# A transformer block on eight cores: another start-up order for the first sequence, with an identity built from one-hot tables

## The chip, the cores and the metric

The kernel runs on all 8 cores of one Trainium2 chip. Every core takes 4 of the 32 sequences and holds its own copy of the weights; the cores don't exchange anything. The metric is the device time of the slowest core in microseconds (us), of which the profile accounts for the span from a core's first to its last instruction. Engines are named as in the profile: PE is TensorE (PEld its weight loads), DVE is VectorE, ACT is ScalarE, POOL is GpSimd, and SP is the engine that issues most DMAs.

## The reference

Each sequence `x` has 256 rows (tokens) of 128 numbers; there are 8 heads of 64.

```python
def _layernorm(x, axis=-1, eps=1e-05):
    m = jnp.mean(x, axis=axis, keepdims=True)
    v = jnp.var(x, axis=axis, keepdims=True)
    return (x - m) / jnp.sqrt(v + eps)

# attention, on layernorm(x)
qkv = jnp.einsum('bte,fe->btf', x, Wqkv)
q = q + pe[None, None]
k = k + pe[None, None]
scores = jnp.einsum('bhtd,bhsd->bhts', q, k) / jnp.sqrt(jnp.asarray(D, q.dtype))
scores = jnp.where(causal[None, None], scores, jnp.asarray(-jnp.inf, q.dtype))
probs = jax.nn.softmax(scores, axis=-1)
attn = jnp.einsum('bhts,bhsd->bhtd', probs, v)
out = jnp.einsum('btf,ef->bte', out, Wo)

# the block; ffn is three products with 128x128 matrices, then tanh(h + bias)
x = x + _layernorm(_L0_attn_ref(_layernorm(x, axis=-1), L0_attn_Wqkv, L0_attn_Wo), axis=-1)
x = x + _layernorm(_L0_ffn_ref(_layernorm(x, axis=-1), ...), axis=-1)
```

## The kernel before, in words

A core works on 4 sequences (`b` = 0 to 3) of two tiles of 128 rows (`t` = 0, 1). The heads go in pairs, so there are 16 units `u` (4 pairs in each of 4 sequences). One unit passes through a projection to q and k (`make_qk`, TensorE), adding the position table (`keep_qk`, VectorE), scores (`make_scores`), mask and row maximum (`row_max`, VectorE, the custom operation), exponentials (`exps`, ScalarE), scaling (`scale_probs`, mostly GpSimd), transposes, and the product with the values. Behind the four units of a sequence come the output product, its normalisation and the feed-forward part.

Each engine's program is written out by hand, as one list of calls. An engine goes through its list strictly in order and waits on semaphores, so a wait holds up all that stands behind it on that engine. The DMAs of SP and of ACT go out in the order of their lists as well.

x and the weights are split into a high part, rounded to the short float form that TensorE takes at full rate, and a low part, the rest. `round_w(i)` (ScalarE) makes the high part of the weights' piece `i`, `take_w_rest(i)` the low part (VectorE for piece 0, GpSimd for 1 to 3); `keep_x_hi(b)` and `keep_x_lo(b)` do this for the transposed x. A projection is six products: high with high, low weights with high x, high weights with low x, each for q and for k. Pieces 0 and 1 of the weights belong to the first two pairs, piece 2 to the other two, piece 3 to the values.

The start-up, which the change touches, runs thus for sequence 0:

- SP issues tile 0 of x, then weights piece 0, the position table `pe`, pieces 1 and 2, the mask, the second sequence (`load_x(1)`), piece 3 and the rest. ACT issues tile 1 of x, then the 128x128 identity (64 KB, L297 and L298).
- VectorE: statistics and moments of both tiles (L651, L661), eps (L645), mean subtracted (L667), and tile 0 scaled by rstd (L673). GpSimd makes rstd of both tiles as a power of -0.5 (L497). ScalarE scales tile 1 (L309).
- TensorE runs 19 products of zeros (`warm_up`, L953) from the start, transposes both tiles against the identity (`turn_x`, L964), runs 3 more products of zeros, and then `make_qk(0)`, `make_qk(1)`, `make_scores(0)`, `make_qk(2)`, `make_scores(1)`, `make_scores(2)`.
- ScalarE copies the transposed x as its high part (L313), VectorE takes the low part (L689), having made the low part of weights piece 0 just before (L592).
- VectorE then goes on with `keep_qk(0)` (L700), the statistics of sequence 1 (`stats_x(1)`, L628, which waits for `load_x(1)`), `keep_qk(1)`, the moments of sequence 1, `row_max(0)` (L712), `keep_qk(2)`.

Of the kernel before, what the change touches and what calls it, by code (L numbers as in the profile page):

```python
# [14 lines left out]
P = 128  # L15
# [23 lines left out]
X_HI_BY = ("act", "dve", "act", "dve")  # L39
# [7 lines left out]
    "x": ("dve", "pool", "pool", "dve"),  # L47
# [17 lines left out]
def share(by, i):  # L65

    return by[:i + 1].count(by[i])


def constants(T, D):  # L70
# [6 lines left out]
    return np.ascontiguousarray(pe_t), np.ascontiguousarray(causal), np.eye(P, dtype=np.float32)  # L77


def build_block(nc, x, w_qkv_t, w_o_t, w_ffn, bias, out, H):  # L80
# [13 lines left out]
    pe_np, mask_np, ident_np = constants(T, D)  # L94
    pe_dram = nc.inline_tensor(pe_np, name="pe_table").ap()
    mask_dram = nc.inline_tensor(mask_np, name="causal_mask").ap()
    ident_dram = nc.inline_tensor(ident_np, name="identity").ap()
# [4 lines left out]
    with ExitStack() as ctx:  # L102
# [24 lines left out]
        ident = sb("ident", [P, P])  # L127
# [3 lines left out]
        def each(name, shape, dt=F32, n=B):  # L131
# [17 lines left out]
        ident_in, pe_in, mask_in, wo_in, ffn_in, bias_in = (  # L149
            sem(n) for n in ("ident_in", "pe_in", "mask_in", "wo_in", "ffn_in", "bias_in"))  # L150
# [26 lines left out]
        x_first_summed = sem("x_first_summed")  # L177
        x_first_centered, x_first_normed_dve, x_first_normed_act, x_pool_centered, ffn_pool_centered = (
            sem(n) for n in ("x_first_centered", "x_first_normed_dve", "x_first_normed_act", "x_pool_centered", "ffn_pool_centered"))
# [88 lines left out]
        def _(sp):  # L268
# [7 lines left out]
            load_w(0)  # L276
            sp.dma_start(pe[:, :], pe_dram).then_inc(pe_in, 16)
            load_w(1)
# [17 lines left out]
        def _(act):  # L296
            act.dma_start(x_in[0][:, 1, :], x_dram[:, 0, 1, :]).then_inc(x_first_loaded[1], 16)  # L297
            act.dma_start(ident[:, :], ident_dram).then_inc(ident_in, 16)  # L298
# [6 lines left out]

            def norm_x_first():
                act.wait_ge(x_first_centered, 1)
                act.wait_ge(norms["x"]["rstd_made"], 1)
                nc.scalar.mul(xn[0][:, 1, :], xn[0][:, 1, :], rstd_of("x", 0, 1)).then_inc(x_first_normed_act, 1)  # L309
# [77 lines left out]
            def add_eps(name, b, t=None):  # L387
                n = norms[name]
                if name == "attn":
                    act.wait_ge(squares_summed, part(b, t) + 1)  # L390
                else:
                    act.wait_ge(n["moments_taken"], part(b, t) + 1)
# [3 lines left out]
            norm_x_first()  # L396
            round_w(0)
            keep_x_hi(0)
# [73 lines left out]
        def _(pool):  # L472
# [5 lines left out]

            def take_w_rest(i):
# [4 lines left out]
            def add_eps(name, b, t=None):  # L484
# [3 lines left out]
                else:  # L488
                    pool.wait_ge(n["moments_taken"], part(b, t) + 1)
# [9 lines left out]

            def norm_x(b):  # L500
                n = norms["x"]
                pool.wait_ge(n["rstd_made"], b + 1)
# [760 lines left out]
```

## Time and profile before

| | us |
|---|---|
| time, median of 2 runs | 78.06 (78.03 to 78.1) |
| the profiled execution's own time | 78.0 |
| span of its longest core (core 3) | 75.9 |
| spans of the 8 cores | 75.0 to 75.9 |

The page of the profile was taken on core 5 (span 75.7); the rows below are of core 3 where nothing else is said. Start times count from the core's first instruction. A row of the timeline has the start, the length, engine, line, operation, output and input, count, and in brackets how long the engine stood idle before it and what ended that. Lengths of products overlap, since they are pipelined: the pace is read from a row that groups several. A DMA's time runs from its issue to its landing, when its semaphore has counted fully.

### The profile page before, as it was taken

To read this page: it belongs to the slowest core of one execution; us is meant where nothing else is said; L and a number is where in the kernel's file an instruction comes from. 1 tells how busy PE (TensorE), PEld (TensorE's weight loads), DVE (VectorE), ACT (ScalarE), POOL (GpSimd) and SP (SyncE) were. 2 spreads that over 40 slices of the span, in tenths; PEclk is the share of its full clock that TensorE was granted. 3 is DMA by queue.
4 is the path that set the end of the run, shared out by engine and by line. 5 is a ranking of instruction groups with operands and counts; after the bars stand their busy time and mean duration, and the time that the engine had idled before them with its cause. 6 is when DMAs were issued, how large, how long until landed. Compare 5 with 4: busy or idle time off the path is not lost.

```text
span 75.7 us, 2116 instructions; the slowest of 8 cores (75.0 to 75.9 us)
## 1 busy us (share of the span) xinstructions
PE 67.0 (88%) x690; PEld 55.9 (74%) x690; DVE 61.3 (81%) x280; ACT 55.8 (74%) x214; POOL 43.6 (58%) x71
## 2 busy tenths in 40 slices
PE   4998878999999999999999999999999999986100
PEld 3755766979899879988887987997789977873000
DVE  0444499999999999998967959998887898779970
ACT  1634338999999699697938899799969978246720
POOL 3043569974919999830695009338925764664740
PEclk9999999999999999999999999999999999999855
DMA  0849960000000000000000000000000000211003
GB/s 9 218 75 297 296 196 17 4 9 0 4 0 0 0 9 0 0 0 0 4 9 0 0 0 9 4 0 0 0 13 0 0 0 0 69 31 38 0 23 116
DMA packets 4042, 2.75 MB, mean 36 GB/s; under 512 B 320, under 2 KB 3776, under 8 KB 4032
## 3 DMA queue, kind: packets, MB, share of 16 engines
q1 hardware_dynamic: 3600, 2.43, 11.1%
q10 hardware_dynamic: 432, 0.20, 0.9%
q8 instruction: 5, 0.08, 0.5%
q14 instruction: 5, 0.04, 0.2%
HBM read 2.10 MB, written 0.52 MB: 35 GB/s over the span
## 4 chain that ended last, share of the span: by engine, by line
PE 65%; DVE 13%; DMA 7%; SPq 3%; ACT 3%; issue 2%; POOL 2%; DVEq 0%
PE banks L997 15%; PE banks L1020 11%; PE banks L1034 7%; DMA x_in<-in_x 7%; PE banks L1008 7%; PE banks L975 4%; PE banks L976 4%; PE banks L980 4%; PE banks L988 3%; PE banks L990 2%; PE banks L989 2%; ACT pt L349 2%; DVE ffn_stats L628 2%; SPq L273 2%; DVE ffn L773 1%
## 5 line engine op out<-in xcount | busy, mean ns | idle before, releaser
L331 ACT ACTIVATE probs<-banks,neg_max 128x256 f32<-128x256 f32 (+1 forms) x64 | 26.2, 437 | 2.0 <-DVE neg_max L712 1.8
L537 POOL TENSOR_TENSOR probs<-probs,inv_sum 128x512 f32<-128x512 f32 (+1 forms) x26 | 20.9, 826 | 6.7 <-DVE inv_sum L718 6.7
L712 DVE CUSTOM_DVE_ANT_0 banks<-banks,mask 128x256 f32<-128x256 f32 (+1 forms) x64 | 20.8, 388 | 1.2 <-PE banks L997 1.0
L997 PE MATMUL banks<-qk 64*128 64x256 f32 (+1 forms) x128 | 14.4, 345 | 0.4 <-DVE qk L700 0.4
L349 ACT COPY pt<-banks 128x512 f32<-128x512 f32 (+1 forms) x26 | 11.3, 503 | 4.2 <-PE banks L1008 4.2
L331 ACT ACTIVATION_READ_ACCUMULATOR probs<-banks,neg_max 128x1 f32 x64 | 14.2, 221 | 0.0
L997 PEld LDWEIGHTS banks<-qk 64*128 64x128 f32 x128 | 11.0, 186 | 3.0 <-DVE qk L700 0.6
L1020 PE MATMUL banks<-pt,vals 128*64 128x256 f32 (+1 forms) x128 | 11.7, 331 | 0.0
L700 DVE TENSOR_TENSOR qk<-banks,pe 128x512 f32<-128x512 f32 x16 | 10.8, 678 | 1.1 <-PE banks L980 1.0
L1020 PEld LDWEIGHTS banks<-pt,vals 128*64 128x64 f32 x128 | 8.0, 137 | 2.8
L975 PE MATMUL banks<-xt_hi,w_hi 128*128 128x256 f32 x32 | 8.9, 301 | 0.9 <-POOL w_lo L481 0.9
L712 DVE DVE_READ_ACCUMULATOR2_ANT neg_max<- 128x1 f32 x64 | 9.0, 141 | 0.0
L976 PE MATMUL banks<-xt_hi,w_lo 128*128 128x256 f32 x32 | 8.2, 279 | 0.0
L1008 PE MATMUL banks<-ident,probs 64*128 64x64 f32 x192 | 7.9, 223 | 0.0
L1008 PEld LDWEIGHTS banks<-ident,probs 64*128 64x128 f32 x192 | 7.2, 138 | 0.5 <-issue 0.4
L975 PEld LDWEIGHTS banks<-xt_hi,w_hi 128*128 128x128 f32 x32 | 6.0, 188 | 1.9 <-issue 1.2
L980 PE MATMUL banks<-xt_lo,w_hi 128*128 128x256 f32 x32 | 6.3, 277 | 0.0
L976 PEld LDWEIGHTS banks<-xt_hi,w_lo 128*128 128x128 f32 x32 | 6.0, 189 | 0.2
L1034 PE MATMUL banks<-wo,heads_t 128*128 128x128 f32 x48 | 6.0, 277 | 0.0
L953 PE MATMUL banks<-warm 128*128 128x256 bf16 x22 | 5.1, 419 | 1.0 <-POOL warm L473 1.0
L1034 PEld LDWEIGHTS banks<-wo,heads_t 128*128 128x128 f32 x48 | 5.6, 192 | 0.2 <-issue 0.2
L497 POOL TENSOR_TENSOR x_rstd<-x_var_eps,half_power 128x2 f32<-128x2 f32 x4 | 2.9, 718 | 4.6 <-DVE x_var_eps L645 4.4
(94 smaller groups left out, 119.1 us busy)
## 6 DMA issues: line engine op xcount, KB each, us to landing
w_raw<-in_w_qkv_t SPq DMA_DIRECT2D x2, 256.0 KB, 5.5
x_in<-in_x SPq DMA_DIRECT2D x3, 128.0 KB, 5.7
out_x<-x SPq DMA_DIRECT2D x3, 128.0 KB, 2.0
w_raw<-in_w_qkv_t SPq DMA_DIRECT2D x2, 128.0 KB, 3.4
wo<-in_w_o_t SPq DMA_DIRECT2D x1, 256.0 KB, 6.0
w_ffn_sb<-in_w_ffn SPq DMA_DIRECT2D x1, 192.0 KB, 5.8
pe<-pe_table SPq DMA_DIRECT2D x1, 128.0 KB, 4.3
x_in<-in_x SPq DMA_DIRECT2D x1, 64.0 KB, 2.1
```

Of the source, the lines that this page charges most:

```text
L331: ins = nc.scalar.activation(some[:, h, lo:hi], scores_place(u, h)[:, lo:hi], ACT.Exp, bias=neg_max[:, u, i:i + 1], scale=-1.0, accum_out= ...
L349: ins = nc.scalar.copy(to, source)
L537: ins = nc.gpsimd.tensor_tensor(some, some, inv, ALU.mult)
L700: nc.vector.tensor_tensor(qk[u][:, :, :], qk_place(u).rearrange("p (a t) -> p a t", a=2), pe[:, :].unsqueeze(1).to_broadcast([P, 2, T]), A ...
L712: ins = nc.vector.tensor_tensor_reduce(some, some, mask[:, t * P:2 * P], -SCALE, HIGHEST, ALU.add, ALU.min, neg_max[:, u, i:i + 1])
L975: mm(to, w_hi[:, f], xt_hi[b][:, :], start=(a == 0), stop=False, skip_group_check=True)
L976: mm(to, w_lo[:, f], xt_hi[b][:, :], start=False, stop=False, skip_group_check=True)
L980: ins = mm(to, w_hi[:, f], xt_lo[b][:, :], start=False, stop=True, skip_group_check=True)
L997: ins = mm(scores_place(u, h)[:, at:at + keys], qk[u][r, 0, q_lo:q_lo + P], qk[u][r, 1, 0:keys], start=(at == 0), stop=True, skip_group_ch ...
L1008: ins = nc.tensor.transpose(turned_place(u, f)[:, n * D:(n + 1) * D], some[r, h, lo:lo + P], ident[r, r])
L1020: ins = mm(to[h * D:(h + 1) * D, :], vals[b][:, s, f:f + D], rhs[slot][:, h, :], start=(s == 0), stop=(s == 1))
L1034: ins = mm(attn_place(b, t), heads_t[b][:, p, columns(t)], wo[:, p, :], start=(p == 0), stop=(p == PAIRS - 1))
```

## The change

- ACT issues first a new table of one-hot columns (128 rows of 24 numbers, 12 KB), then tile 1 of x. The identity is no longer loaded; GpSimd builds it as a product of two broadcast parts of the table (`make_ident`), ahead of the first rstd.
- SP issues pieces 0 and 1 of the weights, then `pe`.
- VectorE takes statistics, moments and eps of tile 0, then of tile 1, then normalises each tile in one operation. GpSimd makes rstd tile by tile. ScalarE has no part in the first normalisation.
- VectorE makes the high part of the first x as well, and the low part of weights piece 0 comes behind both parts of x.
- In every projection the products with the low weights come last, and their wait stands right ahead of them.
- TensorE runs 16 products of zeros at the start in place of 19, 2 between the two transposes, and 4 between projections 0 and 1.

The diff, cut to its core:

```diff
-X_HI_BY = ("act", "dve", "act", "dve")
+X_HI_BY = ("dve", "dve", "act", "dve")
...
             load_w(0)
+            load_w(1)
             sp.dma_start(pe[:, :], pe_dram).then_inc(pe_in, 16)
-            load_w(1)
...
+            act.dma_start(one_hots[:, :], one_hots_dram).then_inc(one_hots_in, 16)
             act.dma_start(x_in[0][:, 1, :], x_dram[:, 0, 1, :]).then_inc(x_first_loaded[1], 16)
-            act.dma_start(ident[:, :], ident_dram).then_inc(ident_in, 16)
...
-            norm_x_first()
             round_w(0)
-            keep_x_hi(0)
...
+            def make_ident():
+                pool.wait_ge(one_hots_in, 16)
+                nc.gpsimd.tensor_tensor(ident[:, :].rearrange("p (i j) -> p i j", j=16), one_hots[:, 0:8].unsqueeze(2).to_broadcast([P, 8, 16]),
+                                        one_hots[:, 8:24].unsqueeze(1).to_broadcast([P, 8, 16]), ALU.mult).then_inc(ident_made, 1)
...
+            def make_first_rstd(t):
+                n, one = norms["x"], slice(t, t + 1)
+                pool.wait_ge(x_first_eps, t + 1)
+                nc.gpsimd.tensor_tensor(n["rstd"][:, 0, one], n["var_eps"][:, 0, one], half_power[:, one], ALU.pow).then_inc(x_first_rstd, 1)
...
-            make_rstd("x", 0)
+            make_ident()
+            make_first_rstd(0)
+            make_first_rstd(1)
             take_w_rest(1)
...
+            def take_first_moments(t):
                 n = norms["x"]
+                dve.wait_ge(x_first_loaded[t], 16)
+                nc.vector.bn_stats(n["stats"][:, 0, t, :], x_in[0][:, t, :]).then_inc(x_first_summed, 1)
...
+            def norm_first(t):
+                dve.wait_ge(x_first_rstd, t + 1)
+                nc.vector.tensor_scalar(xn[0][:, t, :], x_in[0][:, t, :], mean_of("x", 0, t), rstd_of("x", 0, t),
+                                        ALU.subtract, ALU.mult).then_inc(x_first_normed, 1)
...
                 for a in range(2):
                     f, to = qk_columns(p, a), qk_place(u)[:, a * T:(a + 1) * T]
-                    ins = mm(to, w_hi[:, f], xt_lo[b][:, :], start=False, stop=True, skip_group_check=True)
+                    ins = mm(to, w_lo[:, f], xt_hi[b][:, :], start=False, stop=True, skip_group_check=True)
...
-            warm_up(19, 6)
+            warm_up(16, 6)
             turn_x(0)
             warm_up(3, 6)
             make_qk(0)
+            warm_up(4, 6)
             make_qk(1)
```

VectorE's list at the start of the program, before (`x_first_loaded0` and `1` are the landings of the two tiles):

```order
L651 BN_STATS x_stats<-x_in 128x6 [waits x_first_loaded0]
L651 BN_STATS x_stats<-x_in 128x6 [waits x_first_loaded1]
L661 BN_AGGR x_moments<-x_stats 128x2 [waits x_first_summed] x2
L645 TENSOR_SCALAR x_var_eps<-x_moments 128x2 [waits x_moments_taken]
L667 TENSOR_SCALAR xn<-x_in,x_moments 128x128 [waits x_moments_taken]
L667 TENSOR_SCALAR xn<-x_in,x_moments 128x128
L673 TENSOR_SCALAR xn<-xn,x_rstd 128x128 [waits x_rstd_made,x_first_centered]
L592 TENSOR_TENSOR w_lo<-w_raw,w_hi 128x256 [waits w_hi_made]
L689 TENSOR_TENSOR xt_lo<-banks,xt_hi 128x256 [waits x_hi_kept_by_act]
L700 TENSOR_TENSOR qk<-banks,pe 128x512 [waits qk_made,pe_in]
L628 BN_STATS x_stats<-x_in 128x6 [waits x_loaded1]
```

The same piece of VectorE's list now:

```order
L659 BN_STATS x_stats<-x_in 128x6 [waits x_first_loaded0]
L661 BN_AGGR x_moments<-x_stats 128x2 [waits x_first_summed]
L664 TENSOR_SCALAR x_var_eps<-x_moments 128x1 [waits x_first_moments]
L659 BN_STATS x_stats<-x_in 128x6 [waits x_first_loaded1]
L661 BN_AGGR x_moments<-x_stats 128x2 [waits x_first_summed]
L664 TENSOR_SCALAR x_var_eps<-x_moments 128x1 [waits x_first_moments]
L668 TENSOR_SCALAR xn<-x_in,x_moments,x_rstd 128x128 [waits x_first_rstd] x2
L684 CAST xt_hi<-banks 128x256 [waits x_turned]
L688 TENSOR_TENSOR xt_lo<-banks,xt_hi 128x256 [waits x_hi_kept_by_dve]
L601 TENSOR_TENSOR w_lo<-w_raw,w_hi 128x256 [waits w_hi_made]
L699 TENSOR_TENSOR qk<-banks,pe 128x512 [waits qk_made,pe_in]
L637 BN_STATS x_stats<-x_in 128x6 [waits x_loaded1]
```

Both normalisations now stand behind the wait for tile 1, the high part of x has come over from ScalarE, and the low part of the weights has moved behind the low part of x.

TensorE's list from the transposes through projection 0 to the first product of projection 1, before:

```order
L964 MATMUL banks<-ident,xn 128x128 [waits x_first_normed_dve,ident_in]
L964 MATMUL banks<-ident,xn 128x128 [waits x_first_normed_act]
L953 MATMUL banks<-warm 128x256 x3
L975 MATMUL banks<-xt_hi,w_hi 128x256 [waits w_lo_made_by_dve,x_hi_kept_by_act]
L976 MATMUL banks<-xt_hi,w_lo 128x256
L975 MATMUL banks<-xt_hi,w_hi 128x256
L976 MATMUL banks<-xt_hi,w_lo 128x256
L980 MATMUL banks<-xt_lo,w_hi 128x256 [waits x_lo_kept]
L980 MATMUL banks<-xt_lo,w_hi 128x256
L975 MATMUL banks<-xt_hi,w_hi 128x256 [waits w_lo_made_by_pool,x_hi_kept_by_act]
```

And now:

```order
L964 MATMUL banks<-ident,xn 128x128 [waits x_first_normed,ident_made]
L952 MATMUL banks<-warm 128x256 x2
L964 MATMUL banks<-ident,xn 128x128 [waits x_first_normed]
L952 MATMUL banks<-warm 128x256 x3
L975 MATMUL banks<-xt_hi,w_hi 128x256 [waits w_hi_made,x_hi_kept_by_dve]
L975 MATMUL banks<-xt_hi,w_hi 128x256
L979 MATMUL banks<-xt_lo,w_hi 128x256 [waits x_lo_kept]
L979 MATMUL banks<-xt_lo,w_hi 128x256
L984 MATMUL banks<-xt_hi,w_lo 128x256 [waits w_lo_made_by_dve]
L984 MATMUL banks<-xt_hi,w_lo 128x256
L952 MATMUL banks<-warm 128x256 x4
L975 MATMUL banks<-xt_hi,w_hi 128x256 [waits w_hi_made,x_hi_kept_by_dve]
```

The wait for the low weights has moved from the first product of a projection to its fifth, and fillers stand between the transposes and between the projections.

## Rows read from the trace of the kernel before

**Rows 1.** Cores: span and mean granted clock of TensorE.
```profile
core 0: 75.3 us, clock 0.965
...
core 3: 75.9 us, clock 0.967
```

**Rows 2.** Windows, core 3: length, busy PE, PEld, DVE, ACT, POOL, clock, DMA share, GB/s.
```profile
20.00:70.00 50.00, 49.20 (x571) 42.21 (x569) 44.23 (x202) 41.39 (x166) 29.90 (x45) 1.00 0.02 7
```

**Rows 3.** Chain of waits of core 3, from its front: start, length, what.
```profile
3.53 5.91 DMA x_in<-in_x
...
12.56 0.92 PE banks L997 x8
```

**Rows 4.** Timeline of core 3, the start-up.
```profile
0.75 0.41 ACTq L297 DMA_DIRECT2D x_in<-in_x  x1
...
1.00 4.24 PE L953 MATMUL banks<-warm 128*128 128x256 bf16 x19 [1.00 <-POOL warm L473]
...
1.19 0.45 ACTq L298 DMA_DIRECT2D ident<-identity  x1
...
3.36 0.49 DVE L651 BATCH_NORM_STATS2 x_stats<-x_in 128x6 f32<-128x128 f32 x2 [3.36 <-DMA x_in<-in_x]
...
4.42 0.79 POOL L497 TENSOR_TENSOR x_rstd<-x_var_eps,half_power 128x2 f32<-128x2 f32 x1 [3.27 <-DVE x_var_eps L645]
...
5.33 0.29 DVE L673 TENSOR_SCALAR xn<-xn,x_rstd 128x128 f32<-128x128 f32 x1 [0.67 <-POOL x_rstd L497]
...
5.76 0.50 PE L964 MATMUL banks<-ident,xn 128*128 128x128 f32 x2 [0.53 <-DVE xn L673]
...
6.04 0.43 DVE L592 TENSOR_TENSOR w_lo<-w_raw,w_hi 128x256 fp32r<-128x256 f32 x1 [0.43 <-ACT w_hi L304]
...
6.30 0.37 ACT L313 CAST xt_hi<-banks 128x256 fp32r<-128x256 f32 x1 [0.29 <-PE banks L964]
...
6.71 0.42 DVE L689 TENSOR_TENSOR xt_lo<-banks,xt_hi 128x256 fp32r<-128x256 f32 x1 [0.24 <-ACT xt_hi L313]
...
8.06 0.36 PE L975 MATMUL banks<-xt_hi,w_hi 128*128 128x256 f32 x1 [0.37 <-POOL w_lo L481]
...
8.92 0.92 PE L997 MATMUL banks<-qk 64*128 64x256 f32 x8
...
10.61 0.41 DVE L712 CUSTOM_DVE_ANT_0 banks<-banks,mask 128x256 f32<-128x256 f32 x1
```

**Rows 5.** Timeline of core 0: its first row maximum.
```profile
9.92 0.43 DVE L712 CUSTOM_DVE_ANT_0 banks<-banks,mask 128x256 f32<-128x256 f32 x1
```

**Rows 6.** Windows of core 3, as in rows 2: two half microseconds of the start.
```profile
3.50:4.00 0.50, 0.50 (x5) 0.34 (x3) 0.50 (x4) 0.00 (x0) 0.00 (x0) 1.00 0.26 16
...
9.00:9.50 0.50, 0.50 (x6) 0.46 (x8) 0.04 (x1) 0.00 (x0) 0.50 (x1) 1.00 1.03 328
```

**Rows 7.** DMA issues of core 3: count, KB each, us from issue to landing.
```profile
x_in<-in_x ACTq DMA_DIRECT2D x1, 64.0 KB, 2.8
ident<-identity ACTq DMA_DIRECT2D x1, 64.0 KB, 4.2
```

**Rows 8.** DMA issues of core 0.
```profile
ident<-identity ACTq DMA_DIRECT2D x1, 64.0 KB, 4.4
```

**Rows 9.** DMA issues of core 5.
```profile
ident<-identity ACTq DMA_DIRECT2D x1, 64.0 KB, 2.6
```

**Rows 10.** Groups of instructions of core 3: busy us, mean ns of one, idle before.
```profile
L497 POOL TENSOR_TENSOR attn_rstd<-attn_var_eps,half_power 128x1 f32<-128x1 f32 x2 | 1.3, 627 | 0.7 <-DVE attn_var_eps L645 0.6
...
L784 DVE TENSOR_SCALAR ffn_n<-ffn_th,ffn_moments,ffn_rstd 128x128 f32<-128x128 f32 x4 | 1.2, 343 | 0.4 <-POOL ffn_rstd L497 0.4
...
L685 DVE CAST xt_hi<-banks 128x256 fp32r<-128x256 f32 x2 | 0.8, 420 | 0.0
...
L511 POOL TENSOR_TENSOR w_ffn_sb<-w_ffn_sb,w_first_mean 128x128 f32<-128x128 f32 x1 | 0.4, 399 | 0.0
```

**Rows 11.** Timeline of core 6: the first product of its projection 0.
```profile
6.48 0.58 PE L975 MATMUL banks<-xt_hi,w_hi 128*128 128x256 f32 x1
```

More of the change, by code:

```diff
@@ L46 @@
 EPS_BY = {
-    "x": ("dve", "pool", "pool", "dve"),
+    "x": ("none", "pool", "pool", "dve"),
     "attn": ("pool", "pool", "dve", "dve", "dve"),
@@ L488, in add_eps @@
                 else:
-                    pool.wait_ge(n["moments_taken"], part(b, t) + 1)
+                    pool.wait_ge(n["moments_taken"], part(b, t) + (0 if name == "x" else 1))
                 var, to = variances(name, b, t)
@@ L655, in stats_x @@
                 stats("x", b, None, x_in[b])
-            def take_moments_x_first():
-                n = norms["x"]
-                for t in range(TT):
-                    dve.wait_ge(x_first_summed, t + 1)
-                    ins = nc.vector.bn_aggr(n["moments"][:, 0, t, :], n["stats"][:, 0, t, :])
-                ins.then_inc(n["moments_taken"], 1)
-            def center_x_first():
-                dve.wait_ge(norms["x"]["moments_taken"], 1)
-                for t in range(TT):
-                    ins = nc.vector.tensor_scalar(xn[0][:, t, :], x_in[0][:, t, :], mean_of("x", 0, t), None, ALU.subtract)
-                ins.then_inc(x_first_centered, 1)
-            def norm_x_first():
-                dve.wait_ge(x_first_centered, 1)
-                dve.wait_ge(norms["x"]["rstd_made"], 1)
-                nc.vector.tensor_scalar(xn[0][:, 0, :], xn[0][:, 0, :], rstd_of("x", 0, 0), None, ALU.mult
-                                        ).then_inc(x_first_normed_dve, 1)
             def norm_x(b):
-                dve.wait_ge(norms["x"]["rstd_made"], b + 1)
+                dve.wait_ge(norms["x"]["rstd_made"], b)
                 for t in range(TT):
@@ L810, in make_out_tile @@
                                                x1[LAST][:, t, :], ALU.mult, ALU.add).then_inc(tile_out_made, 1)
-            stats_x_first()
-            take_moments_x_first()
-            add_eps("x", 0)
-            center_x_first()
-            norm_x_first()
+            take_first_moments(0)
+            take_first_moments(1)
+            norm_first(0)
+            norm_first(1)
+            keep_x_hi(0)
+            keep_x_lo(0)
             take_w_rest(0)
-            keep_x_lo(0)
             keep_qk(0)
@@ L968, in make_qk @@
                 b, p = u // PAIRS, u % PAIRS
+                i = piece_of_pair[p]
                 pe_eng.wait_ge(x_hi_kept[X_HI_BY[b]], share(X_HI_BY, b))
                 if b == 0:
-                    i = piece_of_pair[p]
+                    pe_eng.wait_ge(w_hi_made, i + 1)
+                for a in range(2):
+                    f, to = qk_columns(p, a), qk_place(u)[:, a * T:(a + 1) * T]
+                    mm(to, w_hi[:, f], xt_hi[b][:, :], start=(a == 0), stop=False, skip_group_check=True)
+                pe_eng.wait_ge(x_lo_kept, b + 1)
+                for a in range(2):
+                    f, to = qk_columns(p, a), qk_place(u)[:, a * T:(a + 1) * T]
+                    mm(to, w_hi[:, f], xt_lo[b][:, :], start=False, stop=False, skip_group_check=True)
+                if b == 0:
                     pe_eng.wait_ge(w_lo_made[W_LO_BY[i]], share(W_LO_BY, i))
```

54 lines of the change are left out of this document (25 added, 29 removed).

## The prediction, made before the changed kernel had run

> **What bounds the kernel now.** I read the list of cores first: the time is that of the slowest core, and there core 3 is the last, with core 0 among the quick ones [rows 1]. The profiled execution took 78.0 us, 2.1 more than core 3's span, and the median of the runs shown is 78.06, so sums on core 3's span carry over unchanged. Next the windows: between 20 and 70 us core 3's TensorE works 49.2 of 50 us [rows 2]. The work in that stretch is the same before and after (each projection keeps its six products and six weight loads, in another order), so the end of the kernel moves as the beginning of that dense stretch moves. Then the chain of waits, from its front: it runs over SP's queue into the load of the second sequence, `x_in[1]`, issued as the seventh DMA at 3.53 us, and leaves it 5.91 us later, at 9.44; from there it goes through VectorE to the scores of unit 2 at 12.56, after which TensorE is full [rows 3]. VectorE stands on `stats_x(1)` until that load is there, and the first row maximum follows at 10.61 [rows 4]. I call this path A.
>
> The timeline of the start shows a second path, B: first tiles, moments, rstd, normalisation, transposes, high and low part, projection 0, projection 1, scores 0, first row maximum [rows 4]. On core 3 B would have allowed the row maximum at about 9.95 (scores 0 begin at 8.92 and last 0.92, and a wait takes 0.1), 0.65 before A. On core 0 it comes at 9.92 [rows 5]: there the load was early and B decides. From the row maximum to the end the two cores need the same: 75.9 - 10.61 = 65.3 and 75.3 - 9.92 = 65.4. So the row maximum of the slowest core is the quantity to predict. The change works on B, while the slowest core hangs on A.
>
> **What the change does to path A.** SP's order is the same up to a swap of `pe` with the second piece of weights, so the load of `x_in[1]` stays seventh. What is taken away is 64 KB of identity, against a table of 12 KB on ACT's queue: 52 KB less. At 328 GB/s, the rate just before the load lands, with the DMA engines busy for the whole half microsecond [rows 6], that is 0.16 us; the other bound is nothing, if the two queues don't hold each other up. I take 0.15, since the engines are full. The Trainium skill, DMA: Bandwidth & Descriptors, section Issuing engines are not separate DMA queues, says that DMAs of all issuing engines run on the same 16 engines and interleave. The busy share of 1.03 agrees; by that rule A gains the 0.15, without it 0.
>
> **What it does to path B.** The critical edit is the order of ACT's queue. Tile 1 of the first sequence moves from its first place to its second, behind the table, and is issued where the identity was, at 1.19 us [rows 4]. When does it land there? Nearest is the identity itself: the same place, size and row length. It needed 4.2 us on core 3, and landed at 5.4 [rows 7], 4.4 on core 0, landing at 5.6 [rows 8], and 2.6 on core 5, landing at 3.8 [rows 9]. Tile 1 in the first place took 2.8 us on core 3 [rows 7]; from the new issue that would be 4.0. So on core 3 the landing is bounded by 4.0 and 5.4. I take 5.2: the row of the same place, less 0.2 for the 52 KB that are no longer ahead.
>
> Behind this landing more waits than before. On VectorE `take_first_moments(1)` stands ahead of `norm_first(0)`, so even tile 0's normalisation, whose rstd could be ready by 4.8, is queued behind tile 1's load; on TensorE the first transpose waits for it, and on GpSimd the low parts of the weights wait behind the second rstd. From landing to the first read of the transposed x: statistics to start of the power 0.85 (1.06 for two tiles, from 3.36 to 4.42, less one statistics instruction of half of 0.49) [rows 4]; the power of one column 0.6 (0.627; 0.79 in the first one is the upper bound) [rows 10, 4]; 0.12 to VectorE (the power ends at 5.21, VectorE starts at 5.33) [rows 4]; subtract and multiply in one 0.34 [rows 10]; 0.14 to TensorE; one transpose and the wait 0.3 (two took 0.54) [rows 4]. Sum 2.35: the read starts at 7.55, where it was 6.30.
>
> The identity on GpSimd: a product with both inputs broadcast is not in the trace. An operation of 128x128 with one input broadcast takes 0.40 [rows 10], the lower bound; for the upper one I take four times that. With the table as late as tile 1 was in this place, 0.75 + 2.8 = 3.55 [rows 4, 7], it ends between 3.95 and 5.15, ahead of this transpose and of the second power at 6.05. It costs nothing here; without this cover, with tile 1 at 4.0, it would push that power back by up to 0.9.
>
> From the read on: high part by VectorE 0.42 [rows 10] against 0.37 by ScalarE; low part 0.42 and low part of the weights 0.43, now behind each other on VectorE [rows 4]: 1.33 with the small waits. The last pair of products needs the latter, so projection 0 is through on TensorE 0.23 later, at +1.56. Then 4 fillers at 0.11 (the pace of 0.92 for eight products at full clock), 0.44; projection 1 in six products 0.70; scores 0 and the wait 1.05: +3.75 [rows 4]. Before, the same way was 3.65 long (6.30 to 9.95), because projection 1 waited for GpSimd's low part until 8.06; earlier casts of the weights on ScalarE, now free of the normalisation and of the high part, and the second piece ahead of `pe` take this wait away, and the fillers and the work moved to VectorE use it up. `pe`, issued one place later, is first read when projection 0 is written out, which no case here brings forward, so that costs nothing. The dropped three of 19 fillers, the two between the transposes and the new semaphores lie in waits.
>
> The sum: 7.55 + 3.75 = 11.3 for the first row maximum on core 3, where A alone gives 10.45. Against 10.61 that is 0.7 later: 75.9 + 0.7 + 2.1 = 78.7 us. Core 0, whose identity came at 5.6, would get 11.5 in place of 9.92, and 75.3 + 1.6 + 2.1 = 79.0. I forecast 78.7, with 78.3 to 79.2 for this case: no change by more than 2%, with a small loss inside.
>
> **The rivals.**
> First, tile 1 lands early. If the small table ahead of it lets it through in 2.8 us as in the first place, it is there at 4.0 and B gives 4.0 + 2.35 + 3.75 = 10.1, less than A's 10.45 on core 3. Then A decides there, minus its 0.15: 77.85 us, and no lower, as the fast cores are not the ones that count. For it: the identity on core 5 took 2.6 [rows 9]. Against it: core 0 and core 3 both show above 4 us in this place, and the slowest of eight cores counts.
>
> Second, and slower: the clock of TensorE rises too late. Before, the 19 fillers of core 3 took 4.24 us, 0.22 each, the pace of the 1.2 GHz level, and ran without a gap up to 5.24 [rows 4]; core 6 still needed 0.58 for its first product at 6.48, so it was at the lower level even after three fillers more [rows 11]. Now 16 fillers end at about 4.5, and with tile 1 at 5.2 the first transpose comes no sooner than 6.3: TensorE stands for almost 2 us in the stretch in which the level rose. If a core then goes through its last pair, 4 fillers, projection 1 and scores 0 at 1.2 GHz, each costs as much again: 0.2 + 0.44 + 0.7 + 0.92 = 2.2 us on B, 12.3 with the early landing and 13.5 with the late one: 79.7 to 80.9 us. It decides as soon as one core is still at the lower level when its projection 0 begins. Against it: the fillers between transposes and projections are there, and before no core stayed low once projection 0 was done. The Trainium skill, TensorE: Matmul & The Clock Gate, section What's actually happening, calls the throttled state the default, which activity releases; by this rule the gap speaks for this rival, and the late core 6 agrees.
>
> Third, the load of `x_in[1]` itself moves far: the DMA engines are full before 9.5, but between 3.5 and 4.0 they moved 16 GB/s with a share of 0.26 [rows 6]. If the new order of loads filled such a hole, of 1 to 1.5 us at most, A would come that much earlier, and count only if tile 1 were early too: 76.4 at best. No row says why the hole is there, and SP's order stays, so it has little chance.
>
> **How the numbers follow.** Forecast 0.51; early tile 0.30; low clock 0.17; far earlier load 0.02. A measurement here tells about 2%, 1.56 us, from no change: below 76.5 and above 79.6. The low clock's 79.7 to 80.9 gives nearly all of slower, 0.16, the last rival 0.02 for faster, and 0.82 is left for within 2%. The range: from 77.7, just under the early tile's value, to 80.2, in the lower part of the low clock's; it leaves out some 0.12 above and 0.04 below.
>
> **What would show it.** In the new profile: tile 1's DMA on ACT's queue with 3.5 us or more to landing on at least one core, and VectorE's second statistics waiting for it; `norm_first(0)` behind that; the read of the transposed x after 7 us; the first row maximum of the slowest core near 11.3, released by scores 0 and no longer by the load of `x_in[1]`; 65.3 us from there to the end. I am wrong if tile 1 is there by 4.3 on all cores (then 77.85), if products of projection 1 last twice as long as now (then about 80), or if the rest after the row maximum is not 65.3, for then the dense stretch has changed too.

## The result, and the profile after

The changed kernel takes 82.19 us (median of 11 runs, 81.71 to 82.82) where the kernel before takes 78.15 beside it: a ratio of 1.054 (95% interval 1.050 to 1.059). It is 4.0 us slower, and the forecast was 78.7 with a range up to 80.2. Some executions of a kernel run in a slower state; the medians count them, the ratios leave them out. The profiled execution took 82.39 us, and its longest core is again core 3. The list of cores, against [rows 1]:

```profile
core 0: 77.2 us, clock 0.981
...
core 3: 80.5 us, clock 0.933
...
core 5: 76.0 us, clock 0.972
core 6: 80.0 us, clock 0.929
core 7: 75.3 us, clock 0.985
```

Before, all cores lay between 75.0 and 75.9. Now they are 5 us apart, and the two longest show the lowest mean clock. On every core the first row maximum is followed by 65.5 to 65.7 us, so the spread arises ahead of it: it comes at 14.76 on core 3, 14.41 on core 6, 9.73 on core 7.

The DMA issues of core 3 on ACT's queue, against [rows 7]: tile 1, now second, takes 4.1 us to its landing.

```profile
x_in<-in_x ACTq DMA_DIRECT2D x1, 64.0 KB, 4.1
...
one_hots<-identity_factors ACTq DMA_DIRECT2D x1, 12.0 KB, 2.5
```

Read by the second statistics of VectorE, tile 1 lands at 5.01 to 5.69 on six cores, at 3.75 on core 5 and by 3.47 on core 7. The chain of waits of core 3, against [rows 3], now comes through this load, and no longer through SP's `x_in[1]`:

```profile
1.15 4.10 DMA x_in<-in_x
...
5.28 0.30 DVE x_stats L659
...
6.05 0.59 POOL x_rstd L505
...
6.67 0.75 DVE xn L668
...
7.84 0.44 DVE xt_hi L684
...
8.30 0.42 DVE xt_lo L688
8.72 1.30 DVE w_lo L601
...
10.06 0.79 PE banks L984 x2
10.86 0.88 PE banks L952 x4
11.74 0.43 PE banks L975 x2
...
13.02 1.61 PE banks L1001 x8
...
14.76 0.43 DVE banks L711
```

Set against the sum of the prediction, step by step, in us on core 3 (path B; measured from the start of each row to the start of the next):

| step | forecast | measured | more |
|---|---|---|---|
| tile 1 lands | 5.2 | 5.25 | 0.05 |
| landing to first read of the transposed x | 2.35 | 2.59 | 0.24 |
| high part, low part, low weights, wait for TensorE | 1.33 | 2.22 | 0.89 |
| last pair of projection 0 | 0.23 | 0.80 | 0.57 |
| four fillers | 0.44 | 0.88 | 0.44 |
| projection 1 | 0.70 | 1.28 | 0.58 |
| scores 0 and wait | 1.05 | 1.74 | 0.69 |
| first row maximum | 11.3 | 14.76 | 3.46 |

The path is the forecast one. The four rows from the last pair to scores 0 cost 2.28 more (fillers and projection 1 about double), and the two rows above them 1.13. The timeline of core 3 shows how, against [rows 4]:

```profile
1.00 3.59 PE L952 MATMUL banks<-warm 128*128 128x256 bf16 x16 [1.00 <-POOL warm L469]
...
3.40 0.40 POOL L478 TENSOR_TENSOR ident<-one_hots 128x128 f32<-128x128 f32 x1 [2.25 <-DMA one_hots<-identity_factors]
...
6.37 0.30 PE L964 MATMUL banks<-ident,xn 128*128 128x128 f32 x1 [1.78 <-DVE xn L668]
...
6.61 0.72 POOL L483 TENSOR_TENSOR w_lo<-w_raw,w_hi 128x256 fp32r<-128x256 f32 x1
6.67 0.74 DVE L668 TENSOR_SCALAR xn<-x_in,x_moments,x_rstd 128x128 f32<-128x128 f32 x1 [0.45 <-POOL x_rstd L505]
...
8.30 0.42 DVE L688 TENSOR_TENSOR xt_lo<-banks,xt_hi 128x256 fp32r<-128x256 f32 x1
8.31 0.80 PE L975 MATMUL banks<-xt_hi,w_hi 128*128 128x256 f32 x2 [0.19 <-DVE xt_hi L684]
8.46 1.27 POOL L483 TENSOR_TENSOR w_lo<-w_raw,w_hi 128x512 fp32r<-128x512 f32 x1 [1.13 <-ACT w_hi L307]
8.64 1.37 DVE L601 TENSOR_TENSOR w_lo<-w_raw,w_hi 128x256 fp32r<-128x256 f32 x1
```

Two things are to be seen. TensorE stands for 1.78 us behind its zeros and again later. And two operations of VectorE are long exactly while GpSimd subtracts: the second normalisation, 0.74 where the first took 0.34, and the low part of the weights, 1.37 where it took 0.43 before [rows 4]. The low part of x, between them, has its normal 0.42. The identity on GpSimd took 0.40 and was done at 3.80: the forecast's lower bound, and hidden as it said.

Before, the same two subtractions of GpSimd stood here on core 3:

```profile
7.18 0.73 POOL L481 TENSOR_TENSOR w_lo<-w_raw,w_hi 128x256 fp32r<-128x256 f32 x1 [1.97 <-ACT w_hi L304]
...
8.23 1.29 POOL L481 TENSOR_TENSOR w_lo<-w_raw,w_hi 128x512 fp32r<-128x512 f32 x1 [0.32 <-ACT w_hi L304]
```

So only the first came earlier (6.61 for 7.18, behind a cast of ScalarE that began at 6.07 in place of 6.70), and the later normalisation ran into it. The second came no earlier (8.46 for 8.23): VectorE's low weights came to it, at 8.64 where they began at 6.04 before [rows 4].

The windows of core 3 (columns as in [rows 2], the granted clock is the third from the end):

```profile
7.00:8.00 1.00, 0.53 (x4) 0.35 (x4) 0.58 (x2) 0.24 (x1) 0.33 (x1) 1.00 0.89 263
8.00:9.00 1.00, 0.81 (x5) 0.69 (x4) 0.96 (x3) 0.38 (x1) 0.54 (x1) 0.67 0.88 261
9.00:10.00 1.00, 0.57 (x3) 0.27 (x2) 1.00 (x1) 0.33 (x1) 0.73 (x1) 0.50 0.91 259
...
14.00:15.00 1.00, 1.00 (x8) 0.78 (x5) 0.24 (x1) 0.00 (x0) 0.92 (x3) 0.50 0.00 0
15.00:16.00 1.00, 1.00 (x8) 0.87 (x9) 1.00 (x9) 0.00 (x0) 1.00 (x1) 0.91 0.00 0
```

After the gaps the clock falls back from 2.4 to 1.2 GHz and stays there through projections 0 and 1 and scores 0. Cores 1, 2 and 6 show such a fall too, and before no core showed one. Core 4 has no fall in these windows, but its products of projections 0 and 1 still go at half pace (its first pair takes 0.80, as above): there the level had not risen yet (its transposes took 0.45 and 0.48, those of core 3 0.30 and 0.33).

So the theory to test is: late tile 1, then a gap of TensorE that costs the clock, then VectorE held up by GpSimd.

### The profile page after: what moved, and what is told of

It is laid out like the page before. It is cut to its first block, busy times and chain, and to the rows that moved or that the text cites. A ratio compares the mean times of both kernels' runs of the same rounds, so it can differ in the third digit from the quotient of the medians.

```text
span 80.5 us, 2121 instructions; the slowest of 8 cores (75.3 to 80.5 us)
## 1 busy us (share of the span) xinstructions
PE 70.1 (87%) x693; PEld 57.9 (72%) x693; DVE 63.6 (79%) x281; ACT 55.3 (69%) x212; POOL 44.4 (55%) x73
## 4 chain that ended last, share of the span: by engine, by line
PE 62%; DVE 17%; ACT 7%; DMA 5%; POOL 3%; issue 2%; ACTq 0%; DVEq 0%
PE banks L1001 14%; PE banks L1024 11%; PE banks L1038 7%; PE banks L1012 6%; DMA x_in<-in_x 5%; PE banks L984 5%; PE banks L975 4%; ACT probs L329 4%; PE banks L979 4%; DVE banks L711 3%; ACT pt L347 2%; PE banks L993 2%; PE banks L992 2%; PE banks L994 2%; DVE ffn_stats L637 2%
## 5 line engine op out<-in xcount | busy, mean ns | idle before, releaser
L1001 PE MATMUL banks<-qk 64*128 64x256 f32 (+1 forms) x128 | 15.1, 359 | 0.1
L1001 PEld LDWEIGHTS banks<-qk 64*128 64x128 f32 x128 | 11.5, 195 | 3.0 <-issue 0.7
L975 PE MATMUL banks<-xt_hi,w_hi 128*128 128x256 f32 x32 | 8.0, 334 | 0.3 <-DVE xt_hi L684 0.2
L984 PE MATMUL banks<-xt_hi,w_lo 128*128 128x256 f32 x32 | 7.0, 301 | 0.5 <-DVE w_lo L601 0.5
L979 PE MATMUL banks<-xt_lo,w_hi 128*128 128x256 f32 x32 | 6.9, 299 | 0.0
L984 PEld LDWEIGHTS banks<-xt_hi,w_lo 128*128 128x128 f32 x32 | 5.3, 205 | 0.8 <-DVE w_lo L601 0.8
L307 ACT CAST w_hi<-w_raw 128x256 fp32r<-128x256 f32 (+1 forms) x4 | 2.1, 513 | 5.1 <-DMA w_raw<-in_w_qkv_t 5.1
```

The source lines that it names most:

```text
L975: mm(to, w_hi[:, f], xt_hi[b][:, :], start=(a == 0), stop=False, skip_group_check=True)
L979: mm(to, w_hi[:, f], xt_lo[b][:, :], start=False, stop=False, skip_group_check=True)
L984: ins = mm(to, w_lo[:, f], xt_hi[b][:, :], start=False, stop=True, skip_group_check=True)
L1001: ins = mm(scores_place(u, h)[:, at:at + keys], qk[u][r, 0, q_lo:q_lo + P], qk[u][r, 1, 0:keys], start=(at == 0), stop=True, skip_group_ch ...
```

## The experiments

All kernels compute the whole block. Times are medians; ratios are to the kernel before on the same chip. R is the first row maximum of the core that has it last.

### Is it the gap? More zeros, the same order

```diff
 # changed kernel
-                            warm_up(2, 6)
+                            warm_up(6, 6)
...
-            warm_up(16, 6)
+            warm_up(28, 6)
```

> The changed kernel with 28 products of zeros at the start in place of 16 and 6 between the transposes in place of 2, nothing else. Clock theory: TensorE stays busy until tile 1 is there, no core falls back to the lower level in projections 0 and 1 and scores 0; what remains is the late tile and VectorE's slow operations beside GpSimd: 79.3 to 80.3 us, the row maximum of the slowest core at 11.7 to 12.7. Rival (TensorE's level has no weight, as the way goes over VectorE and GpSimd): 81.5 or more, as the changed kernel.

80.14 us, ratio 1.027 (1.022 to 1.031), R at 12.51. Tile 1 was as late (5.06 to 5.64 on six cores). No core falls, and fillers alone take off half of the loss. The clock theory holds. VectorE is as slow beside GpSimd as before; on core 0:

```profile
8.42 1.27 DVE L601 TENSOR_TENSOR w_lo<-w_raw,w_hi 128x256 fp32r<-128x256 f32 x1
...
9.74 0.50 PE L984 MATMUL banks<-xt_hi,w_lo 128*128 128x256 f32 x2 [0.68 <-DVE w_lo L601]
...
12.42 0.43 DVE L711 CUSTOM_DVE_ANT_0 banks<-banks,mask 128x256 f32<-128x256 f32 x1
```

From the end of that operation to R it is 2.73 here (9.69 to 12.42), where core 3 of the changed kernel needed 4.75 (10.01 to 14.76). So 2.0 of the 2.28 us in the table's last four steps are the clock's; at full pace, too, the forecast's terms for them are some 0.25 short.

### Is it GpSimd? The subtraction waits

```diff
 # the kernel with 28 zeros
             def take_w_rest(i):
                 pool.wait_ge(w_hi_made, i + 1)
+                pool.wait_ge(w_lo_made["dve"], 1)
```

> As the kernel with 28 zeros, and GpSimd takes no low part of the weights before VectorE has made its own low part of piece 0. Theory that VectorE stands still while GpSimd subtracts: both normalisations take 0.34 us on every core (one took 0.74 beside GpSimd), VectorE's low part of the weights takes 0.43 (up to 1.37 in the changed kernel), and the time is 0.4 to 1.0 us under that of the kernel with 28 zeros, unless projection 1 then waits for GpSimd's later low part: that can give back up to 0.7. Rival (those lengths come from something else, as the clock or the transfers): the lengths stay, and the time is the same or later by GpSimd's delay.

79.42 us, 1.017 (1.012 to 1.022), R at 11.93. The timeline of core 4, the one with that R:

```profile
6.29 0.35 DVE L669 TENSOR_SCALAR xn<-x_in,x_moments,x_rstd 128x128 f32<-128x128 f32 x1 [0.45 <-POOL x_rstd L506]
...
8.80 0.42 DVE L602 TENSOR_TENSOR w_lo<-w_raw,w_hi 128x256 fp32r<-128x256 f32 x1
...
9.36 1.97 POOL L484 TENSOR_TENSOR w_lo<-w_raw,w_hi 128x256 fp32r<-128x256 f32 x2 [3.11 <-DVE w_lo L602]
```

On all eight cores the normalisations take 0.34 to 0.35 and the low part of the weights 0.41 to 0.42: the same operations at the same shapes are long only beside GpSimd. 0.7 us goes with it. On core 4 it is no longer the tile that sets the time: it had landed by 4.88, but the 28 zeros took 6.09, and the first transpose came at 6.92.

How VectorE is held up can be read from ends: in the changed kernel GpSimd's subtraction on core 3 ends at 9.73 and VectorE's low part at 10.01, 0.28 later; with 28 zeros on core 0 the two end at 9.41 and 9.69; on cores 4 and 6 of the changed kernel at 9.68 and 9.96, 9.39 and 9.67. VectorE's operation, 0.42 long by itself, ends 0.28 behind GpSimd's each time, so it does most of its work once GpSimd is through. Where VectorE came first, GpSimd was the longer one, on core 1 of the changed kernel:

```profile
8.41 0.42 DVE L601 TENSOR_TENSOR w_lo<-w_raw,w_hi 128x256 fp32r<-128x256 f32 x1
8.45 1.51 POOL L483 TENSOR_TENSOR w_lo<-w_raw,w_hi 128x512 fp32r<-128x512 f32 x1 [1.35 <-ACT w_hi L307]
```

The Trainium skill, SBUF — State Buffer, section 🔬 SBUF: two separate sides, states this as a rule: VectorE and GpSimd share one pair of ports as an exclusive lock, and whichever starts first, a VectorE operation with two SBUF inputs or a GpSimd one, keeps it for the whole instruction. The traces agree, with 1.37 for 0.43 on one side and 1.51 for 1.27 on the other. `xt_lo`, which reads one of its inputs from the banks (the memory that TensorE writes), was not touched (0.42).

### GpSimd's wait without more zeros

```diff
 # changed kernel
             def take_w_rest(i):
                 pool.wait_ge(w_hi_made, i + 1)
+                pool.wait_ge(w_lo_made["dve"], 1)
```

> The changed kernel with one wait added: GpSimd subtracts no low part of the weights before VectorE has made its own of piece 0. 16 zeros as in the changed kernel. Theory: normalisation 0.34 and VectorE's low part 0.42 on every core, worth 0.4 to 1.0 us as it was beside 28 zeros, while falls to the lower level stay: 81.0 to 81.9 us. If both normalisations being early also keeps TensorE busy enough, less: 80. Rival (the added delay of GpSimd's low part costs what it gives): 82.2.

80.61 us, 1.031 (1.023 to 1.038): 1.6 under the changed kernel, more than the 0.4 to 1.0 expected. In this profile only core 6 still shows a fall of the clock (tile 1 at 5.66, R 13.12); on core 3, last with 13.42, the level had not risen when projection 1 began (its four fillers take 1.08). A standstill of VectorE also lengthens TensorE's gaps (0.49 ahead of the last pair on core 3 of the changed kernel), so the two costs are not separate here. How much of the 1.6 is that can't be said, since tile 1 happened to land before 5.0 on five of the cores in this profile.

### Is it the late tile? The order on ACT's queue alone, both ways

Undone in the changed kernel:

```diff
+            act.dma_start(x_in[0][:, 1, :], x_dram[:, 0, 1, :]).then_inc(x_first_loaded[1], 16)
             act.dma_start(one_hots[:, :], one_hots_dram).then_inc(one_hots_in, 16)
-            act.dma_start(x_in[0][:, 1, :], x_dram[:, 0, 1, :]).then_inc(x_first_loaded[1], 16)
...
-            make_ident()
             make_first_rstd(0)
             make_first_rstd(1)
+            make_ident()
```

> The changed kernel with tile 1 issued first on ACT's queue again and the table behind it; on GpSimd both powers for rstd stand ahead of the identity, so that the late table holds up nothing but the transposes. Theory (tile 1 late, then TensorE idle and at its lower clock level, then VectorE slowed beside GpSimd): tile 1 lands at 3.0 to 4.0 us on every core, the gap of TensorE ahead of the first transpose is gone or under 1 us if the table is there by 4.5, the granted clock does not fall again, the first row maximum of the slowest core comes at 10.3 to 10.8, and the time is 77.6 to 78.4 us. Rival (the new order of products, the move of work to VectorE and the fillers cost the time, whatever tile 1 does): above 80 us. Middle case: the table itself, now second, lands at 4.5 to 5.5 and takes tile 1's part as the late one: 78.5 to 80.

79.23 us, 1.015 (1.011 to 1.020): 3 us of the 4 are gone, and it is the middle case. Tile 1 lands by 3.31 to 3.94, and no core of this profile shows a fall of the clock. Such falls are rarer, not gone: in two of the three other executions the longest core has a mean clock of 0.947 and 0.945, as core 1 of the changed kernel had with its fall (0.946). But the table of 12 KB, now second, took 3.7 us on core 3, almost what 64 KB took in this place, so the identity is late. Core 0, with the last R (11.74):

```profile
5.80 0.48 PE L964 MATMUL banks<-ident,xn 128*128 128x128 f32 x1 [1.20 <-POOL ident L478]
...
7.43 0.80 PE L975 MATMUL banks<-xt_hi,w_hi 128*128 128x256 f32 x2
...
10.65 0.92 PE L1001 MATMUL banks<-qk 64*128 64x256 f32 x8
```

A gap of 1.2 us, and projection 0 is still at half pace.

Done alone in the kernel before (table first, tile 1 second, identity by GpSimd; 19 zeros):

```diff
 # kernel before
+            act.dma_start(one_hots[:, :], one_hots_dram).then_inc(one_hots_in, 16)
             act.dma_start(x_in[0][:, 1, :], x_dram[:, 0, 1, :]).then_inc(x_first_loaded[1], 16)
-            act.dma_start(ident[:, :], ident_dram).then_inc(ident_in, 16)
...
```

> The kernel before with one part of the change alone: the one-hot table first on ACT's queue, tile 1 second, the identity built by GpSimd. All else as before, 19 zeros included. Theory: tile 1 lands at 5.0 to 5.7 us on most cores, TensorE has a gap ahead of the transposes and is at the lower level again on several cores in the first projections: 80 to 82 us. Rival (the loss comes from the other parts: order of products, VectorE's longer list, fillers): 77.8 to 78.6 us.

80.63 us, 1.033 (1.028 to 1.038). On core 2, the slowest, tile 1 lands at 5.70, and scores 0 take 1.48 where they took 0.92 [rows 4]:

```profile
7.74 0.66 PE L969 MATMUL banks<-ident,xn 128*128 128x128 f32 x2 [2.51 <-DVE xn L678]
...
11.72 1.48 PE L1002 MATMUL banks<-qk 64*128 64x256 f32 x8
```

Cores 4, 6 and 7 show a fall of the clock; on core 2 the level had not risen by scores 0, no window shows a fall there. This one part of the change makes 2.4 of the 4 us. In this kernel all of VectorE's low parts are 0.42 to 0.43, since they still stand ahead of GpSimd's subtractions (7.68 and 8.85 on core 0): the standstill came with the rest of the change.

### Does the gap cost without the late tile?

```diff
 # kernel before
-            warm_up(19, 6)
+            warm_up(8, 6)
```

> The kernel before with 8 products of zeros at the start in place of 19, nothing else: tile 1 is on time, the products, the engines and the order are as before, and only TensorE stands idle for some 2 us before the first transpose. Theory that this gap alone sends TensorE to its lower level for the first projections: on several cores the last pair of projection 0, projection 1 and scores 0 take up to twice as long, the slowest core's row maximum comes at 11 to 12.8, 79 to 80.5 us. Rival (the level costs only together with the late tile, or hardly anything): 77.8 to 78.6 us.

79.06 us, 1.010 (1.002 to 1.019): the low end of the expectation. The profiled execution was the longest of the four (80.1), because core 0 lost another 1.0 us behind R. Core 3, against [rows 4]:

```profile
5.78 0.66 PE L964 MATMUL banks<-ident,xn 128*128 128x128 f32 x2 [2.90 <-DMA ident<-identity]
...
6.91 0.58 PE L975 MATMUL banks<-xt_hi,w_hi 128*128 128x256 f32 x1
...
9.77 1.65 PE L997 MATMUL banks<-qk 64*128 64x256 f32 x8
```

The transposes come where they came before (5.76), but scores 0 take 1.65, and R is 11.0 to 11.8 on all cores. Nothing moved but zeros, so TensorE's idle time by itself costs the clock, 0.8 us by the ratio. No window shows a fall here: with 11 zeros fewer the level had not yet risen at scores 0. That it is less than the 2.2 of the prediction's rival fits what the kernel before has and the changed one lacks: 0.65 of room on this path on core 3, no fillers between the projections, and a wait of 0.37 for GpSimd [rows 4] in which a slow projection 0 hides. It was not taken apart further.

### The order of products alone

```diff
 # kernel before, make_qk
-                    mm(to, w_lo[:, f], xt_hi[b][:, :], start=False, stop=False, skip_group_check=True)
...
+                    ins = mm(to, w_lo[:, f], xt_hi[b][:, :], start=False, stop=True, skip_group_check=True)
```

> The kernel before with the new order of products in every projection (low weights last, their wait in front of the last pair) and nothing else of the change. Theory: it does no harm at the start, since projection 1 can begin before GpSimd's low part is there (it waited until 8.06 on core 3): on the cores where x_in[1] comes early the row maximum is 0 to 0.4 earlier, the slowest core still hangs on x_in[1], 77.7 to 78.3 us. Rival (the order of products is itself a part of the loss): 78.8 or more. Beside this it tells where the 0.2 us behind the row maximum come from: 65.6 to the end if the order of products makes them, 65.4 if not.

77.91 us, 0.997 (0.994 to 1.001): harmless. On core 6, `x_in[1]` landed at 9.53 and R was 10.68, the others lay at 9.63 to 10.08. So path A, as the prediction had it, was the bound of the slowest core in this profile. From R to the end it is 65.2 to 65.4 here, so the order of products is not what adds 0.2 in the changed kernel.

### Tile 1 first and more zeros

The first kernel with tile 1 first, with 28 and 6 zeros, and the old order of products in sequences 1 to 3.

> The changed kernel with tile 1 first on ACT's queue (the table second, the identity behind both powers), 28 zeros at the start and 6 between the transposes, and for sequences 1 to 3 the order of products of the kernel before. Against the run with tile 1 first alone it tells what the lower clock level still cost there. Clock theory: products run at full pace from projection 0 on, the last pair of projection 0 in 0.39 in place of 0.63 us and projection 1 in about 0.75 in place of 1.3; the slowest core's row maximum falls from 11.74 to 10.3 to 10.8: 77.8 to 78.4 us. Rival (tile 1 first left no clock cost, the rest is the table): the row maximum stays above 11.2 and the time at 79. The way from the row maximum to the end is a question of its own: 65.4 us if the new order of products in sequences 1 to 3 had made it 65.6, 65.6 if something in sequence 0 does.

80.02 us, 1.022 (1.013 to 1.030): no gain over 16 zeros (79.23 and 1.015, the intervals overlap), and R is 12.64 where it was 11.74, which neither theory expected. Core 5:

```profile
0.99 5.95 PE L952 MATMUL banks<-warm 128*128 128x256 bf16 x28 [0.99 <-POOL warm L469]
...
6.78 0.27 PE L964 MATMUL banks<-ident,xn 128*128 128x128 f32 x1
...
8.34 1.27 POOL L483 TENSOR_TENSOR w_lo<-w_raw,w_hi 128x512 fp32r<-128x512 f32 x1 [1.42 <-ACT w_hi L307]
...
8.65 1.25 DVE L601 TENSOR_TENSOR w_lo<-w_raw,w_hi 128x256 fp32r<-128x256 f32 x1
```

The products do run at full pace, and the pair that took 0.80 takes 0.50. But where the level rises late, 28 zeros need 5.95 us: the tiles were normalised by 5.13 and the identity built by 5.56, and the transposes stood behind the zeros until 6.78. That pushed VectorE's low part into GpSimd's subtraction. On cores 4 and 6, where the zeros were through earlier, R is 10.5 to 10.6. From R to the end it stays 65.5 to 65.7.

### The four fillers

```diff
 # 28 zeros and GpSimd's wait
             make_qk(0)
-            warm_up(4, 6)
             make_qk(1)
```

> The version with 28 zeros and GpSimd's wait, without the four products of zeros between projections 0 and 1. It measures the prediction's term of 0.44 us for them: projection 1 begins 0.44 earlier unless GpSimd's low part, which now comes after VectorE's, is what projection 1's last pair waits for. Theory: 79.0 to 79.3 against 79.4 us, since that low part ends at about 9.9 on every core and the last pair then waits for it. Rival: the full 0.44: 78.9 or less. Third: without them TensorE falls to the lower level: over 80.

79.15 us, 1.013 (1.007 to 1.019): 0.27 less, which the intervals don't tell apart. The traces do: from the first projection's result on VectorE to R it is 1.83 on core 0 in place of 2.05, so the fillers cost R 0.22 and not 0.44. TensorE itself began projection 1 sooner by 0.37 (0.34 behind the last pair of projection 0 in place of 0.71). The reason that I gave for the rest (GpSimd's low part) was not it alone: VectorE takes the statistics of `x_in[1]` between the two results and then has no pause up to R; the second result follows the first by 1.00 in place of 1.08. No core fell.

### Taking `x_in[1]` off the path

```diff
 # kernel before
-            stats_x(1)
             keep_qk(1)
-            take_moments("x", 1)
             row_max(0)
+            stats_x(1)
+            take_moments("x", 1)
```

> The kernel before with one thing moved: VectorE takes the statistics of the second sequence behind the first row maximum in place of ahead of the second projection's result. It tests the path over the load of x_in[1] that the prediction called the bound of the kernel before. By that theory the slowest core's row maximum falls to what projection 0, projection 1 and scores 0 allow, 9.9 to 10.2, and the time by 0.4 to 0.7 us, to 77.4 to 77.8. Rival: the 0.5 us of statistics, now in VectorE's full stretch, come back behind the row maximum (65.8 to the end in place of 65.4), and the time stays at 78.1.

80.5 us, 1.020 (1.008 to 1.033), a miss. R did fall, to 9.58 to 10.26 on the cores, but from there to the end it takes 66.8 to 68.4. The statistics cost more than their 0.5 in the full stretch. On core 7 VectorE's third projection result comes behind them, 1.91 after R where it came 1.20 after R on core 3 before. GpSimd makes the rstd of these moments ahead of the values' low weights, which now end only at 14.04, and TensorE waits 0.87 for them. Then the granted clock falls, on core 7:

```profile
15.00:16.00 1.00, 1.00 (x6) 0.91 (x5) 0.00 (x0) 1.00 (x6) 1.00 (x2) 0.50 0.00 0
```

Core 6 shows the same, and on these two it is 68.3 and 68.4 from R to the end; on the six cores without a fall it is 66.8 to 67.1. So the late statistics cost some 1.5 us by these waits, and where the clock fell as well, about as much again. The gap does not bring the fall each time: core 0 waited 0.88 and kept its clock.

### A version put together from these

No table: GpSimd writes zeros and sets the diagonal. Tile 1 is first and alone on ACT's queue. 18 zeros, no fillers between projections, VectorE's low weights before both parts of x, the statistics of `x_in[1]` behind the second projection's result, `load_x(1)` ahead of the mask on SP's queue, and for sequences 1 to 3 the old order of products.

```diff
 # changed kernel
-            act.dma_start(one_hots[:, :], one_hots_dram).then_inc(one_hots_in, 16)
...
+                nc.gpsimd.memset(ident[:, :], 0.0).then_inc(one_hots_in, 1)
+                pool.wait_ge(one_hots_in, 1)
+                nc.gpsimd.affine_select(out=ident[:, :], in_=ident[:, :], compare_op=ALU.not_equal, fill=1.0, base=0,
+                                        pattern=[[-1, P]], channel_multiplier=1).then_inc(ident_made, 1)
...
             norm_first(1)
+            take_w_rest(0)
             keep_x_hi(0)
             keep_x_lo(0)
-            take_w_rest(0)
...
-            stats_x(1)
             keep_qk(1)
+            stats_x(1)
...
```

> A version put together from what the runs showed, on the changed kernel: no table and no identity from memory (GpSimd writes zeros and sets the diagonal), so tile 1 is first and alone on ACT's queue; 18 zeros; VectorE's low part of weights piece 0 ahead of both parts of x, before GpSimd begins to subtract; no fillers between projections 0 and 1; the load of x_in[1] ahead of the mask; its statistics behind the second projection's result; old order of products in sequences 1 to 3. Theory: tile 1 at 3.0 to 3.7 on all cores, first transpose at 4.6 to 5.0, projection at full pace, row maximum of the slowest core at 9.2 to 9.8: 76.6 to 77.3 us. Rival: another wait stands right behind (the pieces of the weights, the position table, the mask or x_in[1] from memory), row maximum at 10 or later: 77.6 or more.

77.14 us, 0.986 (0.979 to 0.993): 1.4% faster than the kernel before, and R is 9.57 to 9.77 on all eight cores. The chain of core 1 has no load in it ahead of the row maximum:

```profile
1.00 4.02 PE banks L952 x18
5.02 0.39 PE banks L964
...
7.87 1.31 DVE qk L699 x2
9.18 0.40 DVE x_stats L637 x2
```

With the statistics behind the first row maximum instead:

> As the version before it, with the statistics of the second sequence behind the first row maximum. Theory: the load of x_in[1] is off the path, row maximum at 9.0 to 9.6; 0 to 0.3 us under the version before it. Rival: the statistics come back in VectorE's full stretch: the same time or up to 0.4 more.

80.0 us, 1.012 (0.998 to 1.025), unclear against the kernel before and slower than the version above (executions of 78.7 to 80.0 beside 77.1 to 77.3): R at 9.06 to 9.74, but 66.9 us and more from there to the end, as in the trial on the kernel before.

## Why the prediction was wrong

**Right.** The place of the change (R of the slowest core, path B taking over from path A), the landing of tile 1 (5.25 for 5.2), the identity (0.40, hidden), power and transposes, and, nearly, what follows R (65.7 for 65.3 on core 3). Where tile 1 came early, the second-likeliest case came true: R was 9.73 on core 7 and 10.41 on core 5, where it gave 10.1.

**Wrong, the clock.** The rival "the clock of TensorE rises too late" is what happened, with its price: the last four steps took 2.28 us more than the forecast, 2.0 of them the clock's, where it said 2.2. It had a chance of 0.17 though its condition, a gap of almost 2 us, was computed in the same paragraph and came out as forecast (1.78). The forecast added four steps at full pace behind that gap. My reason against, that before no core stayed low once projection 0 was done, spoke of a kernel in which TensorE had no such gap. What the prediction had as late rise was on four cores, the slowest among them, a fall after a rise; on core 4 it was a late rise. And the two cases were not independent: a late tile brings the gap with it, so most of the 0.51 for the late tile belonged to the rival at 13.5, whose value on core 3 (80.9) the range cut off at 80.2. Even so that rival stops at 13.5: the last 1.26 up to 14.76 stood in no case, and most of it is the next point.

**Wrong, two terms of VectorE.** The normalisation at 0.34 and the low weights at 0.43 were taken from rows in which GpSimd didn't subtract at the same time. The change made GpSimd's first subtraction earlier, so that the normalisation met it, and put VectorE's low weights behind both parts of x, into the time of the second: 0.75 and 1.30 on the chain, 1.28 more, of which shorter waits gave 0.15 back. I had said that the earlier casts take a wait away, and put the low weights behind, without asking what GpSimd does at that time.

**Mis-sized.** The fillers: without them R came 0.22 earlier and not 0.44 at full pace; on the chain of the changed kernel they took 0.88 at half pace.

Open: why from R to the end it is 65.5 to 65.8 in the changed kernel and its relatives and 65.2 to 65.5 in the others (the runs with statistics behind R, and core 0 of the run with 8 zeros, apart). The order of products and the four fillers are excluded.

## What to carry to other kernels

A load that comes late costs twice where it feeds TensorE: its own delay, and the clock of what follows the gap; so the products behind a gap are to be priced at half pace as well, and a rival that follows from the forecast's own numbers shares the forecast's chance. Fillers ahead of it have to last until the data are there but no longer, since at the low level each takes twice the time. Where a change shifts GpSimd earlier or VectorE later, look which two-input operations of theirs now overlap: a duration from a row holds only for the neighbours of that row.

## What the runs showed of the hardware

- On ACT's queue the place decided more than the size: 12 KB took 2.5 us first and 3.7 second, 64 KB 2.3 first and 4.1 second (core 3 of the changed kernel and of the run with tile 1 first). Over the eight cores the ranges are 1.8 to 2.5 and 3.0 to 4.1, 2.1 to 2.7 and 2.2 to 4.5.
- VectorE's subtraction with two inputs in SBUF (the on-chip memory) and GpSimd's hold each other up: 1.37 for 0.42 where GpSimd began first, 1.51 for 1.27 where VectorE did. The normalisation, with one tile and two columns of scalars as inputs, is held up as well (0.74 for 0.34, ending 0.08 behind GpSimd).
- The granted clock in the windows stands at 1.00 before the first rise, while 16 zeros take 3.59 us, 0.22 each. There the level is read from the pace of equal products.
